# A selective-scan block and a mixture of experts in one kernel: 24 of 32 shared tiles in the experts' loop, the other eight ahead of the norms

**Profiler page.** How to read it: one execution, slowest core, us unless ns; L and a number is a source line. 1 busy time by engine, 2 the same in 40 slices (tenths; PEclk the granted TensorE clock), 3 DMA queues, 4 the chain that set the end, 5 groups by cost and what they waited for, 6 DMA issues and landing times. The chain is left out here.

```text
span 1490.8 us, 27518 instructions
## 1 busy us (share of the span) xinstructions
PE 1259.2 (84%) x8578; PEld 1096.5 (74%) x8578; DVE 1054.5 (71%) x3152; ACT 925.9 (62%) x2090; POOL 845.2 (57%) x1039
## 2 busy tenths in 40 slices
PE   2898999999999999999999998278887887739995
PEld 2677787787787787787787786268777887739995
DVE  3788899899899899899899896433233333228995
ACT  2777877877878878878878876423333333315663
POOL 0365566566565565565565565156676776624554
PEclk9999999999999999999999999579898999969998
DMA  5500110010110110110110000467666676524442
GB/s 169 167 15 15 33 39 24 32 37 23 32 37 23 32 37 23 32 37 23 33 36 23 25 24 26 125 169 165 143 158 148 168 170 150 129 46 132 152 158 95
DMA packets 110627, 115.66 MB, mean 78 GB/s; under 512 B 19632, under 2 KB 98800, under 8 KB 110576
## 3 DMA queue, kind: packets, MB, share of 16 engines
q1 hardware_dynamic: 95440, 90.38, 19.2%
q0 software_dynamic: 14336, 23.08, 8.4%
q10 hardware_dynamic: 800, 1.57, 0.3%
HBM read 68.53 MB, written 46.47 MB: 77 GB/s over the span
## 5 line engine op out<-in xcount | busy, mean ns | idle before, releaser
L1024 POOL TENSOR_TENSOR mamba_arena<-mamba_arena 128x512 f32<-128x512 f32 (+2 forms) x384 | 382.8, 1007 | 299.2 <-DVE mamba_arena L803 201.5
L1343 PE MATMUL bank<-xt_hi,wsgu_hi 128*128 128x256 f32 x512 | 151.8, 297 | 35.9 <-DVE xt_lo L1795 22.1
L453 PE MATMUL bank<-identity,mamba_arena 128*128 128x128 f32 x704 | 112.2, 279 | 53.0 <-DVE mamba_arena L912 27.1
L1343 PE MATMUL bank<-xt_lo,wsgu_hi 128*128 128x256 f32 x512 | 146.8, 287 | 0.0
L803 DVE TENSOR_TENSOR mamba_arena<-bank,mamba_arena 128x512 f32<-128x512 f32 (+1 forms) x224 | 136.2, 609 | 14.8 <-PE bank L497 7.9
L1343 PE MATMUL bank<-xt_hi,wsgu_lo 128*128 128x256 f32 x512 | 146.7, 286 | 0.0
L453 PEld LDWEIGHTS bank<-identity,mamba_arena 128*128 128x128 f32 x704 | 84.8, 145 | 79.9 <-issue 26.9
L1343 PEld LDWEIGHTS bank<-xt_hi,wsgu_hi 128*128 128x128 f32 x512 | 100.2, 196 | 37.8 <-DVE xt_lo L1795 23.5
L661 ACT ACTIVATE mamba_arena<-bank 128x512 f32<-128x512 f32 x192 | 100.2, 539 | 9.3 <-PE bank L453 6.8
L1343 PEld LDWEIGHTS bank<-xt_lo,wsgu_hi 128*128 128x128 f32 x512 | 100.3, 196 | 0.4
L1343 PEld LDWEIGHTS bank<-xt_hi,wsgu_lo 128*128 128x128 f32 x512 | 100.0, 195 | 0.0
(11 more groups left out here) (357 smaller groups left out, 4339.3 us busy)
## 6 DMA issues: line engine op xcount, KB each, us to landing
experts_arena<-in_egu SPq DMA_DIRECT2D x64, 256.0 KB, 3.8
routed_sum<-zeros SPq DMA_DIRECT2D x1, 8320.0 KB, 27.0
x_all<-in_x SPq DMA_DIRECT2D x32, 256.0 KB, 2.7
token_table<-mamba_arena SPq DMA_DIRECT2D x64, 128.0 KB, 1.7
normed_transposed<-mamba_arena SPq DMA_DIRECT2D x32, 256.0 KB, 2.0
experts_arena<-normed_transposed SPq DMA_DIRECT2D x32, 256.0 KB, 3.8
experts_arena<-in_edown SPq DMA_DIRECT2D x64, 128.0 KB, 3.4
experts_arena<-routed_sum SPq DMA_DIRECT2D x32, 256.0 KB, 3.2
```

What stands on the lines that cost most here:

```text
L453: return nc.tensor.transpose(out, in_, identity[:, :])
L1024: return nc.gpsimd.tensor_tensor(out, a, b, op)
L1343: last = nc.tensor.matmul(out[:, f * 256:(f + 1) * 256], w[:, k, columns], x[:, k, :], start=n == 0, stop=n == len(parts) - 1)
```

**Timings so far.**

- median of three runs: 1494.43 us (1490.54 to 1496.49)
- profiled execution: time, span: 1492.49 us, 1490.8 us
- mean granted TensorE clock: 0.945 of full speed
- PE busy: 1259.2 us (84%)
- DVE, ACT, POOL busy: 1054.5, 925.9, 845.2 us
- experts' loop with its start: about 955 to 1309 us
- wait of PE between the stages: 22.10 us
- last stage: 1331 to 1490.8 us

**Task.**

```python
x = x + layernorm(mamba2(layernorm(x)))
x = x + layernorm(ffn(layernorm(x)))

def ffn(h):                       # x: 8192 tokens of 256
    gu = x @ shared_gate_up_w     # 256 x 1024
    shared = silu(gu[:, :512]) * gu[:, 512:] @ shared_down_w      # 512 x 256
    shared = shared * sigmoid(x @ shared_gate_w)
    probs = softmax(x @ gate_w)   # 64 experts
    w, idx = top_k(probs, 8); w = w / sum(w)
    # of each expert the first 128 tokens in token order are kept
    gu_e = einsum('ech,ehf->ecf', buf, expert_gate_up_w)          # 64 x 128 x 256
    out_e = einsum('eci,eih->ech', silu(gu_e[..., :128]) * gu_e[..., 128:], expert_down_w)
    y = sum over the 8 picks of out_e[e, slot] * w
    return y + shared
```

**Patch.** Of the 32 shared tiles the experts' loop now takes 24: tile j as before, and every two iterations one more (tile 16 + d), in the banks 6 and 7 and the second set of buffers, its work spread over an even and an odd iteration. Its gated result goes by ScalarE into `shared_now` and by SP into a table in HBM, `shared_rows`. The device's loop now has six passes of two iterations instead of twelve of one. The last stage is written out in full: tiles 24 to 31 go one per step, and the tile of a step is three ahead of the norms (`LEAD = 3`). Their loads no longer stand behind the wait for the scatters. Each step has four norms: two tiles from `shared`, one from `shared_rows` (loaded into `later_shared`), and one straight from PSUM. Three of the four sums are thus a plain add on the DVE. `f_sum` has two sets, the norm is scaled in place (`f_norm` is gone), and epsilon, power and shift of three streams are one instruction each.

```diff
-        def pipeline(eng, iteration, first, last, end):
+        LEAD = 3
+        def halves(eng, iteration):
+            for d in range(2):
+                for odd in range(2):
+                    iteration(2 * d + odd, odd, d)
+            with eng.Fori(2, 8) as d:
+                for odd in range(2):
+                    iteration(2 * d + odd, odd, d)
+            for odd in range(2):
+                iteration(16 + odd, odd, 8)
 # SP, in the experts' loop
+                    if not odd and real(d, 8):
+                        if real(d - 1, 8):
+                            eng.wait_ge(m_xt_split, d)
+                        eng.dma_start(xt[:, 1]..., xnt_d[bass.ds(d + 16, 1), :, :]...).then_inc(m_xt_loaded, 16)
...
+                    if not odd and real(d - 1, 8):
+                        eng.wait_ge(m_shared_ready, d)
+                        eng.dma_start(shared_d[bass.ds(d - 1, 1), :, :]..., shared_now[:, :]).then_inc(later_stored, 16)
 # SP, last stage
+                eng.wait_ge(xt_split, 16)
+                load_tile(0)
+                for t in range(1, LEAD + 1):
+                    eng.wait_ge(m_xt_split, t + 7)
+                    load_tile(t)
+                eng.wait_ge(added11, 256)
+                load_sums(1, 0, routed_loaded1)
...
 # PE, in the experts' loop
                         up_shared(bank[3], 3, 0).then_inc(up_done3, 1)
+                    if odd and real(d, 8):
+                        eng.wait_ge(m_act_ready1, d + 1)
+                        up_shared(bank[7], 3, 1).then_inc(m_up_done3, 1)
...
                         up_shared(bank[4], 0, 0).then_inc(up_done0, 1)
+                    if not odd and real(d, 8):
+                        eng.wait_ge(m_xt_split, d + 1)
+                        if real(d - 1, 8):
+                            eng.wait_ge(m_shared_ready, d)
+                        up_shared(bank[6], 0, 1).then_inc(m_up_done0, 1)
+                        up_shared(bank[7], 1, 1).then_inc(m_up_done1, 1)
+                    if odd and real(d, 8):
+                        eng.wait_ge(m_act_split3, d + 1)
+                        down_shared(bank[6], 0, 1)
...
+                    if not odd and real(d, 8):
+                        eng.wait_ge(m_act_ready0, d + 1)
+                        up_shared(bank[6], 2, 1).then_inc(m_up_done2, 1)
+                    if odd and real(d, 8):
+                        down_shared(bank[6], 1, 1).then_inc(m_down_done1, 1)
 # PE, last stage: up of tile t, then down of tile t - 1
+                OUT = (0, 5, 6, 7)
+                for t in range(9):
+                    if t < 8:
+                        eng.wait_ge(m_xt_split, t + 9)
+                        up_shared(bank[1], 0, t % 2) ... up_shared(bank[4], 3, t % 2)   # each waits for act_ready of tile t - 1
+                    if t > 0:
+                        eng.wait_ge(m_act_split3, t + 8)
+                        down_shared(bank[OUT[(t - 1) % 4]], 0, (t - 1) % 2)
+                        down_shared(bank[OUT[(t - 1) % 4]], 1, (t - 1) % 2).then_inc(m_down_done1, 1)
 # POOL, last stage
+                    if n < 8:
+                        eng.wait_ge(f_mean123, n + 1)
+                        nc.gpsimd.tensor_scalar(fve[:, v, 1:4], fmv[:, v, 1:4, :, 1], EPS, None, ALU.add).then_inc(f_var123, 1)
+                        eng.wait_ge(f_var123, n + 1)
+                        nc.gpsimd.tensor_tensor(frs[:, v, 1:4], fve[:, v, 1:4], minus_half..., ALU.pow).then_inc(f_scale123, 1)
```

More of the change, by code:

```diff
@@ L1220, in build @@
         carry_bank, chunk_bank = bank[4][:, :], bank[5][:, :]
+        LEAD = 3
         def real(j, steps):
             return not is_number(j) or 0 <= j < steps
-        def pipeline(eng, iteration, first, last, end):
-            for i in range(first):
-                iteration(i)
-            if last > first:
-                with eng.Fori(first, last) as i:
-                    iteration(i)
-            for i in range(last, end):
-                iteration(i)
+        def halves(eng, iteration):
[7 more added lines that the diff above has]
+                iteration(16 + odd, odd, 8)
         def tile_of(t, b, j):
@@ L1497, in iteration_r1 @@
                         nc.scalar.activation(silu_s[:, 0, 0], bank[4][:, 0:NB * P], ACT.Silu).then_inc(silu_ready0, 1)
+                    if not odd and real(d - 1, 8):
+                        if real(d - 2, 8):
+                            eng.wait_ge(later_stored, 16 * d - 16)
+                        eng.wait_ge(m_down_done1, d)
+                        eng.wait_ge(m_gate_ready, d)
+                        for b in range(NB):
+                            last = nc.scalar.activation(shared_now[:, b * DM:(b + 1) * DM], bank[6][:, b * DM:(b + 1) * DM], ACT.Copy, scale=gate_s[:, 1, b:b + 1])
+                        last.then_inc(m_shared_ready, 1)
+                    if odd and real(d, 8):
+                        eng.wait_ge(m_up_done2, d + 1)
+                        nc.scalar.activation(silu_s[:, 1, 2], bank[6][:, 0:NB * P], ACT.Silu).then_inc(m_silu_ready2, 1)
                     if real(j1, 16):
@@ L1512, in iteration_r1 @@
                         copy(xt_hi[0][:, :, :], xt[:, 0]).then_inc(xt_high, 1)
+                    if not odd and real(d, 8):
+                        eng.wait_ge(m_xt_loaded, 16 * d + 16)
+                        copy(xt_hi[1][:, :, :], xt[:, 1]).then_inc(m_xt_high, 1)
                     if real(j1, 16):
@@ L1532, in iteration_r1 @@
                         last.then_inc(out_e_ready1, 1)
+                    if odd and real(d, 8):
+                        eng.wait_ge(m_act_ready3, d + 1)
+                        copy(act_hi[1][:, 3], act_s[:, 1, 3]).then_inc(m_act_high3, 1)
                     if real(j0, 16):
@@ L1699, in iteration_r1 @@
                         nc.vector.tensor_tensor(xt_lo[0][:, :, :], xt[:, 0], plain(xt_hi[0][:, :, :]), ALU.subtract).then_inc(xt_split, 1)
+                    if not odd and real(d, 8):
+                        eng.wait_ge(m_xt_high, d + 1)
+                        nc.vector.tensor_tensor(xt_lo[1][:, :, :], xt[:, 1], plain(xt_hi[1][:, :, :]), ALU.subtract).then_inc(m_xt_split, 1)
                     if real(j0, 16):
@@ new lines, in _, with gate_of, split_tile @@
+                halves(eng, iteration_r1)
+                OUT = (0, 5, 6, 7)
+                def gate_of(n):
+                    nc.vector.tensor_scalar(gate_s[:, n % 2, :], of_step(shared_tanh, 24 + n), 1.0, 0.5, ALU.add, ALU.mult).then_inc(m_gate_ready, 1)
+                def split_tile(t):
+                    eng.wait_ge(m_xt_high, t + 9)
+                    nc.vector.tensor_tensor(xt_lo[t % 2][:, :, :], xt[:, t % 2], plain(xt_hi[t % 2][:, :, :]), ALU.subtract).then_inc(m_xt_split, 1)
```

622 lines of the change are left out of this document (277 added, 345 removed).

**Estimate beforehand.** Scatter-adds pace the loop, PE the last stage. 1335.3 + 12 + 4 x 13.3 + 2 x 11 + 23.4, plus 5.5 for the loop, gave a 1451.4 us span, 39.4 below 1490.8: median 1455 us, range 1433 to 1478.

**Outcome.** Change in run time: -2.5%.

The changed kernel takes 1455.86 us (median of four runs, 1450.44 to 1457.65), the kernel before, run beside it, 1492.49 us (1486.82 to 1496.49). The ratio is 0.9751, with a 95% interval from 0.9708 to 0.9794: 36.6 us less. Forecast were 1455 us. That the total fits does not show that the terms do; two of them were wrong and nearly cancelled in the profiled execution.

The account below looks back on a forecast made before the run.

Parts of the forecast that it names:

- Part 1, PE in the loop: Experts' loop: 4.32 us of added matmuls per iteration fit into PE's waits with 1 us to spare; nothing charged.
- Part 1, traffic and start: Experts' loop: 8% more traffic slows 64 scatters, 4.5 us, and cold first matmuls add 1 us; +5.5 us.
- Part 2, step 0 starts at 1335.3: Start of last stage: three tiles run before the sums and decide at 1335.3; sums landed by 1330.5.
- Part 3, steps with a tile, 13.3 us each: Last stage: one tile and four norms per step, DVE work plus waits for POOL; 13.3 us, bounds 11.3 and 15.5.
- Part 3, contention: Last stage: DVE operations stand still beside POOL's other three adds, 1.6 us per step.
- Part 3, power of 128x6: Last stage, POOL's path from last mean to shift: 0.9 us taken, estimated from 0.71 us for 128x2.
- Part 4, the end: Last step to its mean, POOL, hop, ScalarE, POOL's last add and the unchanged 6.1 us: 23.4 us together.
- the first (loop becomes PE's): Experts' loop: PE's waits are part of a ring, so added matmuls cost +69 us; 1519 us, chance 0.07.
- The second (stretched in part): Experts' loop: PE keeps its cold time, +1 us per iteration; 1470 us, chance 0.10.
- The third (POOL's adds block the DVE): Last stage: each POOL add costs the DVE its whole 1.09 us, 2 us per step; 1469 us, chance 0.15.
- The fourth (DVE alone, 8.5 us per step without a tile): Last stage: no wait for POOL, steps of 11.3 and 8.5 us, loop unchanged; 1436 us, chance 0.15.
- The fifth: Whole kernel: gap filled, but cold PE and the loop give everything back; 1490 us, chance 0.03.

Follow-up runs that it names:

- the repeat: The changed kernel run again with no edit: 1456.73 us, ratio 0.9771 to the kernel before.
- The traffic experiment: Changed kernel with two more 256 KB HBM-to-HBM copies per iteration of the experts' loop: 1464.51 us, ratio 0.9810 to the kernel before.
- early load: Changed kernel with each last-stage tile's load issued one step earlier on SP's queue: 1446.08 us, ratio 0.9710 to the kernel before.
- the add behind the power: Changed kernel with earlier tile loads and POOL's add of stream 0 moved behind the last power: 1445.53 us, ratio 0.9694 to the kernel before.
- the fastest version: Changed kernel with earlier tile loads and POOL's add of stream 0 right behind that of stream 2: 1444.35 us, ratio 0.9670 to before.

**Why the prediction was right.**

The direction, the total and the two main mechanisms were right: PE's waits in the loop took the added work, and the lead filled the gap. The steps with a tile were wrong, and that the total fits so well is in part luck: a stall of 6.9 us that I did not foresee stands against 3.9 us by which my term for these steps was too long, and in the profiled execution against a loop term of 5.5 us that did not come. By its steps, against the profiled execution (span 1448.7 us, predicted 1451.4):

- **Part 1, PE in the loop: nothing, right.** The 4.32 us per iteration went into the idle time of L1336 and L1373, and the half clock went with it (0.90 to 1.00, L1400 1.2 us shorter; 1.5 predicted). PE's idle time is now (249.46 - 233.93) / 12 = 1.3 us per iteration, predicted 1.0, and the run with 12 matmuls more shows that this is reserve. The idle time before the transposes is 1.3 us, not below 1, a sign missed slightly; of it only 0.1 us ends with gathered rows. The two idle times that I added to 47.6 us exceed PE's 46.0 by 1.6 us, which is no rounding, but nothing hangs on it. PE's gap between the stages is 2.17 us, predicted 4.
- **Part 1, traffic and start: +5.5 us. Mis-sized for this execution, about right for the median.** Here the last scatter starts 1.0 us earlier than before, so the term is 0 or less. But this was the shortest of four executions; the repeat has the last scatter 7.65 us later. If executions differ in the loop alone, the median one has it at 1321.4 + 5.4 = 1326.8, against 1322.35 in a profile at before's median: +4.4 us. The mean over the seven profiles of the changed loop is 1326.4 (1321.4 to 1330.3), over the three of before 1322.4 (1319.2 to 1325.6): +4.0 us. The traffic experiment gives 3 to 4.5. All are derived, and none settles the term to better than some 3 us. That gathers suffer from the DVE (L1926 against L1971, 0.07 us) my rows did not show: the one gathers counts, the other token rows.
- **Part 2, step 0 starts at 1335.3: right** (1334.78), for the forecast's reason, three tiles behind each other, with the 1.5 us of half clock; that is not there in each execution, and with the full clock step 0 starts 1.4 us earlier behind PE's first matmul (early load). But the 5.5 us of loop were to come on top, so it is the loop's term that fails here.
- **Part 3, steps with a tile, 13.3 us each: this step failed, in both directions.** They take 12.57, 15.53, 15.58 and 12.57, 56.25 in all against 53.2, and two are above the 15.5 us that I had named as the sign of a wrong forecast (in the repeat 15.55 and 16.37). The sentence that failed is "a load has a whole step: hidden". It is not the bandwidth, 178 GB/s on the mean in this stretch. But the load is behind a store in SP's queue, and the store behind POOL's add for stream 0, almost the last thing of the step. I counted transfers and never read what SP's queue holds ahead of L1309, though the list was written out. With the load early, three steps take 12.59 us and the first 11.57, so without this stall my 13.3 is 0.7 us too long, and once 1.7. Nor does 13.3 follow from my terms, 9.7 + 2.1 + 0.4 + 1.6 = 13.8.
- **Part 3, contention.** Of POOL's three other adds I charged 1.6 us per step to the DVE. In a step without a tile the DVE's sums 3 and 2 show 1.19 and 0.79 us instead of 0.68: 0.6 us. In this profile's steps with a tile sum 3 shows none (0.68), and POOL's third add takes 1.66 us instead of 1.09; in step 3 of the repeat it was the DVE that paid. In the step without a tile the third add takes 1.53 us:

```profile
1416.99 1.24 POOL L2012 TENSOR_TENSOR x_all<-x_all,experts_arena 128x512 f32<-128x512 f32 x1 [1.41 <-ACT experts_arena L1644]
1418.19 1.08 POOL L2015 TENSOR_TENSOR x_all<-x_all,experts_arena 128x512 f32<-128x512 f32 x1
1419.23 1.53 POOL L2018 TENSOR_TENSOR x_all<-x_all,experts_arena 128x512 f32<-128x512 f32 x1
```

- **Part 3, power of 128x6: 0.9 us taken, 1.34 measured**, inside my bounds (0.71 to 2.1) and nearer to their middle. It lies on the path in each step: the DVE waits 3.2 us for POOL's scales with a tile and 3.7 without one, predicted 2.1. The steps without a tile take 10.70 to 10.88 us against 11 all the same; the contention that did not come may set it off, which no run shows by itself. My four terms for them, 9.7 - 3.3 + 1.6 + 3.3, make 11.3 and not 11.
- **Part 4, the end: right.** From the last mean's successor on POOL (1433.26) to the end 15.44 us, predicted 15.6. My sign "the last step ends near 1428" was a slip: my own sum gives 1335.3 + 12 + 53.2 + 22 + 7.8 = 1430.3; measured 1433.1 (1432.87 + 0.22).

Together: -0.5 (start) - 5.5 (loop) + 3.5 (steps to the last mean, 98.5 for 95.0) - 0.2 (end) = -2.7 us, the whole distance from 1451.4 to 1448.7.

Of the rivals, the first (loop becomes PE's) is refuted by the scatters' pace and found between 12 and 24 matmuls further on. The second (stretched in part) fell with the clock: 1.00, not cold. The third (POOL's adds block the DVE) is a true mechanism whose victim is mostly POOL in this order; in step 3 of the repeat it is the DVE, for 0.9 us, and the add behind the power makes it the DVE in each step. The fourth (DVE alone, 8.5 us per step without a tile) is not reached even by the fastest version, 9.66. The fifth fell.

**What to carry to other kernels.**

Read each in-order queue that an edit leaves alone as closely as those that it changes: a load with a whole step of time was late because its issue stood behind a store that waits for the step's last add, and a gap that opened in SP's queue stayed shut while the DVE's list held a second lock. Work put into PE's waits was free here up to the size of the waits, but for its traffic, and paid twice, since the granted clock rose from 0.90 to 1.00. Moving POOL's add was worth its whole 1.0 us only in the steps in which no two-input VectorE operation lay beside its new place. Before two variants are compared by one profile each, look whether they had the same granted clock behind the same wait: it was worth 1.4 of 8.4 us here.

**What the runs showed of the hardware.**

- A VectorE operation on 128x6 took 0.17 us alone and 1.05 us with a POOL add of 128x512 begun 0.06 us before it, and ended with that add: the small operation paid the rest of the large one.
- Where a POOL add and a VectorE add of 128x512 start within 0.04 us of each other, either can be the one that waits, in one and the same program: 1.66 and 0.68 us in one profile, 1.08 and 1.60 in another, with POOL's start 0.04 and 0.03 us ahead.
- Behind the same wait of PE of 2.17 us the granted clock of the next 3.30 us was 0.51 in one profile and 1.00 in another, of kernels that are the same up to there; the half clock cost 1.4 us.
- The loop of one and the same program takes 20.83 us per iteration in one execution and 21.37 in another, with scatter landings of 4.0 and 4.6 us (medians): the last scatter starts 7.65 us later, half a per cent of the span. One profile of such a kernel is not its median.
- POOL's power takes 0.71 us for 2 columns and 1.34 us for 6.
